# A recommendation tower on one core: who copies the interaction blocks of a pair's first tile out of PSUM

## The chip, the cores and the metric

One core of a Trainium2 chip runs the whole kernel. The metric is device microseconds of one execution. The engines that matter are TensorE (PE in the profile; PEld is its weight load), VectorE (DVE), ScalarE (ACT) and GpSimd (POOL), which run side by side and meet only at semaphores. Each engine takes its own instructions strictly in the written order.

## The reference

```python
e = jnp.stack([tbl_0[ids[:, 0]], ..., tbl_26[ids[:, 26]]], axis=1)      # 2048 x 27 x 128
z = einsum('bnd,bmd->bnm', e, e)[:, i, j]                               # i < j: 351 products
h = jnp.concatenate([z, dense_ctx], axis=1)                             # 2048 x 367
h = jnp.maximum(h @ W_top1 + b_top1, 0.0)                               # 512
h = jnp.maximum(h @ W_top2 + b_top2, 0.0)                               # 256
y = h @ W_top3                                                          # 1
```

27 tables are looked up for each of 2048 samples, all pairs of the 27 vectors of a sample are multiplied, and a three-layer network gives one number. All in fp32.

## The kernel before

The 2048 samples are 16 tiles of 128, worked in 8 pairs (`PAIRS`) of an A tile (s = 0) and a B tile (s = 1). Pair 0 is written out ahead of a loop, pairs 1 to 6 run in the loop (`Fori`), and pair 7 is written out behind it.

**Lookups.** Seventeen tables are gathered row by row by GpSimd's indirect DMAs (L229); TensorE transposes four of them at a time (`transpose(s, k, g)`, L259, turns A0 to A4 and B0 to B4). Ten small tables stay in SBUF: VectorE writes a one-hot matrix (`compare(k, g)`, L483) and TensorE multiplies it with the table (`look_up`, L244, turns S0, S2, ... S8 of two tables each). The products of all fifteen turns of a pair share three PSUM banks (`ps_t`), and ScalarE copies each turn into `emb` (`copy_tile`, L373; `copy_small`, L366). A bank may be written again only when its last turn has been copied out: `TURN_BANK` says that S0 of the next pair uses the bank of B1, B3 that of B0, and B4 that of B2.

**Products.** A pair's 256 samples are four units of 64: units 0 and 1 are tile A, units 2 and 3 tile B. `multiply(u, g)` (L269) does one 27 x 27 product per sample into `ps_g[u % 2]`, so unit u needs the bank that unit u - 2 has left. The 64 products lie in four groups of 16 samples (four partition groups of a bank). Leaving it is `copy_blocks` (L135): four copies for each group of 16. Before the change ScalarE copies groups 2 and 3 (eight copies) and VectorE groups 0 and 1 (eight copies) of every unit, each from its own `unit(u, g)`. Then ScalarE rounds the unit for the matmuls (`split_high`, L386) and VectorE takes the rest (`split_low`, L506).

**Network.** TensorE does `layer1` (L283) and `layer2` (L291) of the pair before between the lookups; ScalarE takes layer 1 out (`layer1_act`, L390), VectorE layer 2 (`score`, L511, L514).

**Order around the change.** It is written out by hand. TensorE: `multiply(2, g-1)`, `multiply(3, g-1)`, lookups 2 and 3, then layer 1 and lookups 4 to 9 interleaved, `layer2(0)`, B0, `multiply(0, g)`, `layer2(1)`, B1, `multiply(1, g)`, B2, lookups 0 and 1 of the next pair, B3, B4. ScalarE's part of it is `tile_b`: copy B0, unit 0, copy B1, `split_high(0)`, unit 1, copy B2, `split_high(1)`, copy B3, copy B4. So the lookup of S0 waits for ScalarE's copy of B1, B4 for its copy of B2, and `multiply(2, g)` for its copy of B4 (L263). In pair 7 there are no lookups 0 and 1 between B2 and B3.

Of the kernel before, what the change touches and what calls it, by code (L numbers as in the profile page):

```python
# [17 lines left out]
QUADS = P // QUAD  # L18
# [3 lines left out]
UNITS = WIDE // UNIT  # L22
# [16 lines left out]
def turn_slots(k):  # L39
    return min(4, LARGE - 4 * k)  # L40


def turns_until(name, g):
    return (g + 1) * PAIR_TURNS + TURN_ORDER.index(name) + 1
# [11 lines left out]
def tower(nc, ids, ids_small, large_tables, small_tables, ctx_t, w1, w1_sides, b1, w2, b2, w3, out):  # L56
# [3 lines left out]
    with ExitStack() as stack:  # L60
# [3 lines left out]
        def sem(name):  # L64
            return stack.enter_context(nc.semaphore(name))
# [53 lines left out]
        unit_out_act = sem("unit_out_act")  # L119
        unit_out_dve = sem("unit_out_dve")  # L120
# [9 lines left out]
        def copy_blocks(copy, u, which, done):  # L130
            for j in which:
                for q in range(QUADS):
                    n = min(SLOT, FEATURES - q * SLOT)
                    b = u * UNIT + j * SETS
                    last = copy(inter[QUAD * q:QUAD * q + FEATURES, 0:n, b:b + SETS],  # L135
                                ps_g[u % 2][QUAD * j:QUAD * j + FEATURES, :, q * SLOT:q * SLOT + n]
                                .rearrange("p c m -> p m c"))
            last.then_inc(done, 1)

        def unit_of(u):  # L140
            return slice(u * UNIT, (u + 1) * UNIT)
# [6 lines left out]
        def chunks_of(table, k):  # L148
            return table[:, CHUNK_AT[k]:CHUNK_AT[k + 1], :].rearrange("p c d -> p (c d)")

        def staged(k):
            return stage[:, k % STAGES, 0:TABLE_CHUNKS[k] * DIM]
# [82 lines left out]
        def _(pe):  # L235
# [26 lines left out]
            def multiply(u, g):  # L262
                pe.wait_ge(turn_out, turns_until("A4" if u < UNITS // 2 else "B4", g))  # L263
                pe.wait_ge(unit_out_act, g * UNITS + (u + 1))
                pe.wait_ge(unit_out_dve, g * UNITS + (u + 1))
                for c in range(SETS):
                    for j in range(QUADS):
                        one = emb[:, u * UNIT + j * SETS + c, 0:FEATURES]
                        last = nc.tensor.matmul(ps_g[u % 2][QUAD * j:QUAD * j + FEATURES, c, 0:FEATURES],  # L269
                                                one, one, start=True, stop=True)  # L270
                last.then_inc(unit_done, 1)
# [81 lines left out]
            g = PAIRS - 1  # L353
# [8 lines left out]
        @block.scalar  # L362
        def _(act):
            def copy_small(k, g):
                act.wait_ge(looked_up, g * SMALL + (k + 4))
                nc.scalar.copy(emb[:, :, LARGE + k:LARGE + k + 2],  # L366
                               ps_t[TURN_BANK[f"S{k}"]][:, :].rearrange("p (f b) -> p b f", f=2)
                               ).then_inc(turn_out, 1)

            def copy_tile(s, k, g):  # L370
                n = turn_slots(k)
                act.wait_ge(transposed, g * (2 * TURNS) + (s * TURNS + k + 1))
                nc.scalar.copy(emb[:, s * P:(s + 1) * P, 4 * k:4 * k + n],  # L373
                               ps_t[TURN_BANK["AB"[s] + str(k)]][:, 0:n * P].rearrange("p (f b) -> p b f", f=n)
                               ).then_inc(turn_out, 1)

            def unit(u, g):
                act.wait_ge(unit_done, g * UNITS + (u + 1))
                copy_blocks(nc.scalar.copy, u, (2, 3), unit_out_act)

            def split_high(u, g):
                if u == 0:
                    act.wait_ge(ctx_in, 16 * g + 16)
                act.wait_ge(unit_out_act, g * UNITS + (u + 3))
                act.wait_ge(unit_out_dve, g * UNITS + (u + 3))
                nc.scalar.copy(inter_h[:, :, unit_of(u)], inter[:, :, unit_of(u)]).then_inc(inter_high, 1)  # L386

            def layer1_act(c, g):
                act.wait_ge(layer1_done, g * H_CHUNKS + (c + 1))
                nc.scalar.activation(hid1[:, c, :], ps_h[c % 2][:, 0:WIDE], ACT.Relu,  # L390
                                     bias=b1_sb[:, c:c + 1]).then_inc(layer1_out, 1)

            def high_table(n):
                act.wait_ge(table_in[n], 16)
                nc.scalar.copy(chunks_of(table_h, n), staged(n)).then_inc(table_high, 1)

            def high_weights(j):
                act.wait_ge(w1_in[j], 16)
                nc.scalar.activation(w1_sb[:, j, :], stage_w1(j), ACT.Copy, scale=sides[:, 0, j:j + 1]
                                     ).then_inc(w1_high, 1)  # L400

            def tile_b(g):
                copy_tile(1, 0, g)
                unit(0, g)
                copy_tile(1, 1, g)
                split_high(0, g)
                unit(1, g)
                copy_tile(1, 2, g)
                split_high(1, g)
                copy_tile(1, 3, g)  # L410
                copy_tile(1, 4, g)

            def last_units(g):
                unit(2, g)
                split_high(2, g)
                unit(3, g)
                split_high(3, g)

            def pair(g):
                last_units(g - 1)  # L420
                copy_small(0, g)
                copy_small(2, g)
                copy_tile(0, 0, g)
                layer1_act(0, g - 1)
                copy_tile(0, 1, g)
                layer1_act(1, g - 1)
                copy_small(4, g)
                layer1_act(2, g - 1)
                copy_tile(0, 2, g)
                layer1_act(3, g - 1)  # L430
                copy_small(6, g)
                copy_tile(0, 3, g)
                copy_small(8, g)
                copy_tile(0, 4, g)
                tile_b(g)

            act.dma_start(ids_sb[:, 2 * LARGE:], ids[:, 2 * LARGE:]).then_inc(ids_rest, 16)
            act.sem_inc(unit_out_act, 2)
            act.sem_inc(turn_out, PAIR_TURNS)
            act.sem_inc(layer2_out, 2)  # L440
            act.sem_inc(looked_up, 2)
            act.sem_inc(inter_low, UNITS)
            high_table(0)
            high_table(1)
            high_table(2)
            copy_small(0, 0)
            high_table(3)
            high_table(4)
            high_table(5)
            copy_small(2, 0)  # L450
            copy_tile(0, 0, 0)
            high_table(6)
            copy_tile(0, 1, 0)
            high_table(7)
            copy_small(4, 0)
            copy_tile(0, 2, 0)
            high_table(8)
            high_table(9)
            copy_small(6, 0)
            copy_tile(0, 3, 0)  # L460
            copy_small(8, 0)
            copy_tile(0, 4, 0)
            act.wait_ge(inter_zero, 1)
            act.wait_ge(sides_in, 16)
            for j in range(SLOT):
                high_weights(j)
            tile_b(0)
            act.wait_ge(weights_in, 16 * 4)
            with act.Fori(1, PAIRS) as g:
                pair(g)  # L470
            g = PAIRS - 1
            last_units(g)
            for c in range(H_CHUNKS):
                layer1_act(c, g)

        @block.vector
        def _(dve):
# [22 lines left out]
            def unit(u, g):  # L500
                dve.wait_ge(unit_done, g * UNITS + (u + 1))
                copy_blocks(nc.vector.tensor_copy, u, (0, 1), unit_out_dve)
# [14 lines left out]
            def pair(g, final=False):  # L517
                unit(2, g - 1)
                unit(3, g - 1)
                split_low(2, g - 1)  # L520
                split_low(3, g - 1)
                for k in range(4, SMALL):
                    compare(k, g)
                if not final:
                    compare(0, g + 1)
                    compare(1, g + 1)
                unit(0, g)
                score(0, g - 1)
                split_low(0, g)
                unit(1, g)  # L530
                score(1, g - 1)
                if not final:
                    compare(2, g + 1)
                    compare(3, g + 1)
                split_low(1, g)
# [29 lines left out]
            compare(1, 1)  # L565
            for j in range(SLOT):
                split_weights(j)
            unit(0, 0)
            split_low(0, 0)
            unit(1, 0)  # L570
            compare(2, 1)
            compare(3, 1)
            split_low(1, 0)
# [3 lines left out]
            g = PAIRS - 1  # L577
# [77 lines left out]
```

## Time and profile before

| | |
|---|---|
| median of 3 runs | 410.79 us (410.72 to 412.58) |
| the profiled execution | 408.31 us, of it the span 406.5 us |
| TensorE, VectorE, ScalarE, GpSimd busy | 85%, 76%, 44%, 66% of the span |
| one pair of the loop | about 44.0 us |
| granted TensorE clock | 0.962 in the mean, 1.00 in the middle of the loop |

The span starts with the tables' loading (to about 50 us); the pairs follow at 44 us each, and behind the last one the network's layers run alone. GpSimd's share is its issuing of gathers. "issue" is time in which an engine waited for nothing that the profile shows. Matmuls are pipelined: the start of one group, not the modelled end of the last, says when TensorE went on.

### The profile page before, as it was taken

The page shows a single profiled execution, that of the slowest core. Times are in us where ns is not written, and L with a number is a line of the kernel's source. Part 1 is how long each engine was busy: PE and PEld are TensorE (multiplying, and loading weights), DVE is VectorE, ACT ScalarE, POOL GpSimd, SP SyncE. Part 2 cuts the span into 40 slices and gives each one's busy share as a digit, 9 for nine tenths or more (in the row PEclk, how much of TensorE's full clock was granted, in tenths as well). Part 3 has the DMA queues.
Part 4 walks back from the last instruction along what each step waited for, and adds up shares of the span by engine and source line. Part 5 has one row for each costly group of instructions (what it writes and reads, how often), then busy time and mean ns, then how long its engine had stood idle before and what let it go on. Part 6 is the DMA issues. An engine that isn't in the chain of part 4 may idle for free.

```text
span 406.5 us, 14596 instructions
## 1 busy us (share of the span) xinstructions
PE 345.4 (85%) x6288; PEld 325.1 (80%) x6288; DVE 307.8 (76%) x436; ACT 180.1 (44%) x458; POOL 267.2 (66%) x280
## 2 busy tenths in 40 slices
PE   0775656799889999899989998999999997999566
PEld 0665646699779998899879988899889986999565
DVE  5799887667599687987798679967898778863731
ACT  2354173532347236631555335722663155523731
POOL 6788777777777777777777777777777777500000
PEclk9999898599999999999999999999999999999869
DMA  7997269433422432333333342354233333200000
GB/s 171 271 278 276 52 187 98 102 89 84 94 67 74 98 94 62 81 94 86 82 78 81 87 94 63 78 99 94 63 79 94 85 83 81 56 0 4 3 2 1
DMA packets 24232, 37.23 MB, mean 92 GB/s; under 512 B 6672, under 2 KB 17552, under 8 KB 24208
## 3 DMA queue, kind: packets, MB, share of 16 engines
q1 hardware_dynamic: 15360, 18.92, 19.3%
q0 software_dynamic: 8704, 17.84, 18.7%
q8 instruction: 18, 0.29, 0.3%
q10 hardware_dynamic: 144, 0.12, 0.1%
q14 instruction: 6, 0.05, 0.0%
HBM read 36.85 MB, written 0.01 MB: 91 GB/s over the span
## 4 chain that ended last, share of the span: by engine, by line
PE 56%; DVE 25%; issue 10%; ACT 6%; DMA 1%; DVEq 0%; SPq 0%; ACTq 0%
PE ps_t L244 26%; DVE onehot L483 16%; PE ps_h L283 12%; PE ps_g L269 8%; PE ps_h L291 7%; DVE inter L135 5%; PE ps_t L259 3%; ACT inter L135 3%; DVE table_l L491 1%; ACT inter_h L386 1%; ACT emb L373 1%; DVE inter_l L506 1%; DMA hid<-w 1%; DVE hid L511 1%; DVE hid L514 0%
## 5 line engine op out<-in xcount | busy, mean ns | idle before, releaser
L229 POOL DMA_INDIRECT rows<-tbl,ids_sb x272 | 266.3, 979 | 84.0 <-issue 81.4
L483 DVE TENSOR_TENSOR onehot<-ids_wide,ps_rows 128x2048 fp32r<-128x2048 int32 (+1 forms) x80 | 190.0, 2391 | 41.3 <-PE ps_t L244 37.0
L244 PE MATMUL ps_t<-onehot,table_h 128*128 128x256 f32 x672 | 174.8, 297 | 29.8 <-DVE table_l L491 14.8
L244 PE MATMUL ps_t<-onehot,table_l 128*128 128x256 f32 x672 | 169.7, 290 | 0.0
L244 PEld LDWEIGHTS ps_t<-onehot,table_h 128*128 128x128 f32 x672 | 133.5, 199 | 34.3 <-issue 20.6
L244 PEld LDWEIGHTS ps_t<-onehot,table_l 128*128 128x128 f32 x672 | 133.7, 199 | 0.0
L135 DVE COPY inter<-ps_g 27x112 f32<-27x112 f32 (+1 forms) x256 | 67.1, 262 | 33.4 <-PE ps_g L269 30.1
L135 ACT COPY inter<-ps_g 27x112 f32<-27x112 f32 (+1 forms) x256 | 62.0, 242 | 42.7 <-PE ps_g L269 39.8
L269 PE MATMUL ps_g<-emb 128*27 128x27 f32 x4096 | 55.1, 197 | 22.6 <-issue 10.9
L269 PEld LDWEIGHTS ps_g<-emb 128*27 128x27 f32 x4096 | 46.8, 107 | 32.9 <-issue 28.3
L366 ACT COPY emb<-ps_t 128x512 f32<-128x512 f32 x40 | 31.5, 803 | 67.4 <-PE ps_t L244 67.2
L373 ACT COPY emb<-ps_t 128x512 f32<-128x512 f32 (+1 forms) x80 | 43.7, 556 | 21.7 <-PE ps_t L259 21.3
L259 PE MATMUL ps_t<-ident,rows 128*128 128x128 f32 x272 | 41.7, 274 | 1.8 <-ACT emb L373 1.8
L390 ACT ACTIVATE hid<-ps_h,b_sb 128x256 f32<-128x256 f32 x32 | 15.2, 476 | 62.3 <-PE ps_h L283 62.3
L283 PE MATMUL ps_h<-inter_h,w_sb 128*128 128x256 f32 x224 | 33.9, 292 | 3.6 <-ACT inter_h L386 3.6
L259 PEld LDWEIGHTS ps_t<-ident,rows 128*128 128x128 f32 x272 | 31.7, 141 | 3.7 <-issue 2.0
L283 PEld LDWEIGHTS ps_h<-inter_h,w_sb 128*128 128x128 f32 x224 | 30.3, 197 | 3.7 <-issue 3.7
L283 PE MATMUL ps_h<-inter_l,w_sb 128*128 128x256 f32 x224 | 32.8, 286 | 0.0
L291 PE MATMUL ps_h<-w_sb,hid 128*128 128x256 f32 x128 | 30.9, 386 | 0.6 <-ACT hid L390 0.6
L283 PEld LDWEIGHTS ps_h<-inter_l,w_sb 128*128 128x128 f32 x224 | 29.7, 193 | 0.0
L291 PEld LDWEIGHTS ps_h<-w_sb,hid 128*128 128x128 f32 x128 | 23.1, 190 | 3.6 <-ACT hid L390 0.8
L506 DVE TENSOR_TENSOR inter_l<-inter,inter_h 128x448 fp32r<-128x448 f32 x32 | 20.0, 625 | 5.1 <-ACT inter_h L386 4.9
(22 smaller groups left out, 71.7 us busy)
## 6 DMA issues: line engine op xcount, KB each, us to landing
ids_wide<-ids_small SPq DMA_DIRECT2D x80, 128.0 KB, 3.3
rows<-tbl,ids_sb POOLq DMA_INDIRECT x272
stage<-small SPq DMA_DIRECT2D x8, 512.0 KB, 9.0
stage<-small SPq DMA_DIRECT2D x2, 640.0 KB, 6.3
hid<-w SPq DMA_DIRECT2D x5, 256.0 KB, 6.7
w_sb<-w SPq DMA_DIRECT2D x2, 256.0 KB, 7.2
w_sb<-w SPq DMA_DIRECT2D x1, 512.0 KB, 4.4
inter<-dense_ctx SPq DMA_DIRECT2D x8, 32.0 KB
```

Source lines behind the costliest of these rows:

```text
L135: last = copy(inter[QUAD * q:QUAD * q + FEATURES, 0:n, b:b + SETS], ps_g[u % 2][QUAD * j:QUAD * j + FEATURES, :, q * SLOT:q * SLOT + n] .r ...
L229: nc.gpsimd.indirect_dma_start(rows[:, s, i, :], None, large_tables[i], bass.IndirectOffsetOnAxis(ap=ids_sb[:, t * LARGE + i:t * LARGE + i ...
L244: last = nc.tensor.matmul(to, part[:, CHUNK_AT[k] + c, :], onehot[:, k % 2, c, :], start=(c == 0 and part is table_h), stop=(c == TABLE_CH ...
L259: last = nc.tensor.transpose(bank[:, i * P:(i + 1) * P], rows[:, s, 4 * k + i, :], ident[:, :])
L269: last = nc.tensor.matmul(ps_g[u % 2][QUAD * j:QUAD * j + FEATURES, c, 0:FEATURES], one, one, start=True, stop=True)
L283: last = nc.tensor.matmul(ps_h[c % 2][:, 0:WIDE], w1_sb[:, j, c * P:(c + 1) * P], part[:, j, :], start=(j == 0 and part is inter_h), stop= ...
L291: last = nc.tensor.matmul(ps_h[s][:, 0:HID2], hid1[:, j, s * P:(s + 1) * P], w2_sb[:, j, :], start=(j == 0), stop=(j == H_CHUNKS - 1))
L366: nc.scalar.copy(emb[:, :, LARGE + k:LARGE + k + 2], ps_t[TURN_BANK[f"S{k}"]][:, :].rearrange("p (f b) -> p b f", f=2)).then_inc(turn_out, 1)
L373: nc.scalar.copy(emb[:, s * P:(s + 1) * P, 4 * k:4 * k + n], ps_t[TURN_BANK["AB"[s] + str(k)]][:, 0:n * P].rearrange("p (f b) -> p b f", f ...
L390: nc.scalar.activation(hid1[:, c, :], ps_h[c % 2][:, 0:WIDE], ACT.Relu, bias=b1_sb[:, c:c + 1]).then_inc(layer1_out, 1)
L483: nc.vector.tensor_tensor(onehot[:, k % 2, 0:n, :], ids_wide[:, k % IDS, :].unsqueeze(1).to_broadcast([P, n, WIDE]), ps_rows[:, first:firs ...
L506: nc.vector.tensor_tensor(inter_l[:, :, unit_of(u)], inter[:, :, unit_of(u)], inter_h[:, :, unit_of(u)].bitcast(fp32), ALU.subtract).then_ ...
```

## The change

For units 0 and 1 (tile A) ScalarE copies all four groups, sixteen copies a unit, and VectorE's `unit(0, g)` and `unit(1, g)` go. Units 2 and 3 stay shared. The waits follow: `multiply(0)` and `multiply(1)` still wait for both engines to have left units 2 and 3 of the pair before, `multiply(2)` and `multiply(3)` for ScalarE alone, and `split_high` waits for VectorE's semaphore only in units 2 and 3.

```diff
             def multiply(u, g):
                 pe.wait_ge(turn_out, turns_until("A4" if u < UNITS // 2 else "B4", g))
                 pe.wait_ge(unit_out_act, g * UNITS + (u + 1))
-                pe.wait_ge(unit_out_dve, g * UNITS + (u + 1))
+                if u < UNITS // 2:
+                    pe.wait_ge(unit_out_dve, g * (UNITS // 2) + (u + 1))
...
             def unit(u, g):
                 act.wait_ge(unit_done, g * UNITS + (u + 1))
-                copy_blocks(nc.scalar.copy, u, (2, 3), unit_out_act)
+                copy_blocks(nc.scalar.copy, u, range(QUADS) if u < UNITS // 2 else (2, 3), unit_out_act)
...
                 act.wait_ge(unit_out_act, g * UNITS + (u + 3))
-                act.wait_ge(unit_out_dve, g * UNITS + (u + 3))
+                if u >= UNITS // 2:
+                    act.wait_ge(unit_out_dve, g * (UNITS // 2) + (u + 1))
...
                     compare(1, g + 1)
-                unit(0, g)
                 score(0, g - 1)
                 split_low(0, g)
-                unit(1, g)
                 score(1, g - 1)
```

In pair 0, ahead of the loop, `unit(0, 0)` and `unit(1, 0)` leave VectorE's list too.

ScalarE, in the loop, from the wait for unit 0 on. Before (L378 is the wait for the products, L135 are the copies, L373 the copy of B1, L386 `split_high(0)`):

```order
L378 ISA
L135 COPY inter<-ps_g 27x7x16 x3
L135 COPY inter<-ps_g 27x6x16
L135 COPY inter<-ps_g 27x7x16 x3
L135 COPY inter<-ps_g 27x6x16
L372 REGISTER_ALU
L373 COPY emb<-ps_t 128x128x4
L383 ISA
L384 REGISTER_ALU
L386 CAST inter_h<-inter 128x7x64
```

The same place after the change, up to the copy of B1 (L374 there):

```order
L379 ISA
L135 COPY inter<-ps_g 27x7x16 x3
L135 COPY inter<-ps_g 27x6x16
L135 COPY inter<-ps_g 27x7x16 x3
L135 COPY inter<-ps_g 27x6x16
L135 COPY inter<-ps_g 27x7x16 x3
L135 COPY inter<-ps_g 27x6x16
L135 COPY inter<-ps_g 27x7x16 x3
L135 COPY inter<-ps_g 27x6x16
L373 REGISTER_ALU
L374 COPY emb<-ps_t 128x128x4
```

Eight copies more stand ahead of the copy of B1, and as many, in unit 1, ahead of the copy of B2.

VectorE, in the loop, behind the comparison for table 1 of the next pair. Before (L501 is the wait for unit 0, L511 and L514 `score(0)`, L506 `split_low(0)`):

```order
L501 ISA
L135 COPY inter<-ps_g 27x7x16 x3
L135 COPY inter<-ps_g 27x6x16
L135 COPY inter<-ps_g 27x7x16 x3
L135 COPY inter<-ps_g 27x6x16
L510 ISA
L511 TENSOR_TENSOR hid<-ps_h,b_sb 128x256
L513 REGISTER_ALU
L514 ISA
L514 SCALAR_TENSOR_TENSOR hid,y_sb<-hid,w_sb 128x256
L506 TENSOR_TENSOR inter_l<-inter,inter_h 128x7x64
```

After the change (L513 and L516 are `score(0)`, L508 `split_low(0)`):

```order
L512 ISA
L513 TENSOR_TENSOR hid<-ps_h,b_sb 128x256
L515 REGISTER_ALU
L516 ISA
L516 SCALAR_TENSOR_TENSOR hid,y_sb<-hid,w_sb 128x256
L507 ISA
L508 TENSOR_TENSOR inter_l<-inter,inter_h 128x7x64
```

The eight copies are gone, the rest keeps its order; unit 1 likewise. TensorE's instructions keep their order throughout.

## Rows read from the trace of the kernel before

**Rows 1.** Page, part 1: busy us (share of the span) xinstructions.

```profile
PE 345.4 (85%) x6288; PEld 325.1 (80%) x6288; DVE 307.8 (76%) x436; ACT 180.1 (44%) x458; POOL 267.2 (66%) x280
```

**Rows 2.** Page, part 4: the chain that ended last, by engine.

```profile
PE 56%; DVE 25%; issue 10%; ACT 6%; DMA 1%; DVEq 0%; SPq 0%; ACTq 0%
```

**Rows 3.** One pair by windows: us, PE, PEld, DVE, ACT, POOL busy, PEclk, DMA.

```profile
205.00:249.00 44.00, 41.97 (x789) 39.50 (x788) 36.03 (x55) 20.47 (x55) 33.34 (x36) 1.00 0.35 83
```

**Rows 4.** TensorE's waits in that pair: us in total, times, longest.

```profile
PE ps_g L269 <- ACT emb L373: 1.0, 1, 1.0
PE ps_t L244 <- DVE onehot L483: 0.3, 1, 0.3
```

**Rows 5.** ScalarE from `multiply(0)` to B4: start us, us, instructions [idle before].

```profile
241.85 2.02 ACT L135 COPY inter<-ps_g 27x112 f32<-27x112 f32 x8 [1.62 <-PE ps_g L269]
243.90 0.59 ACT L373 COPY emb<-ps_t 128x512 f32<-128x512 f32 x1
244.38 0.57 ACT L386 CAST inter_h<-inter 128x448 fp32r<-128x448 f32 x1
245.80 2.02 ACT L135 COPY inter<-ps_g 27x112 f32<-27x112 f32 x8 [0.85 <-PE ps_g L269]
247.85 0.59 ACT L373 COPY emb<-ps_t 128x512 f32<-128x512 f32 x1
250.33 0.86 ACT L373 COPY emb<-ps_t 128x512 f32<-128x512 f32 x2 [1.43 <-PE ps_t L259]
```

**Rows 6.** TensorE in the same stretch: the first matmul of S0, and multiply(2).

```profile
245.78 0.36 PE L244 MATMUL ps_t<-onehot,table_h 128*128 128x256 f32 x1
...
251.45 2.51 PE L269 MATMUL ps_g<-emb 128*27 128x27 f32 x185 [1.04 <-ACT emb L373]
```

**Rows 7.** Page, part 5: the unit copies by engine: busy, mean ns | idle.

```profile
L135 DVE COPY inter<-ps_g 27x112 f32<-27x112 f32 (+1 forms) x256 | 67.1, 262 | 33.4 <-PE ps_g L269 30.1
L135 ACT COPY inter<-ps_g 27x112 f32<-27x112 f32 (+1 forms) x256 | 62.0, 242 | 42.7 <-PE ps_g L269 39.8
```

**Rows 8.** Timeline at unit 2, pair of rows 3: ScalarE, VectorE, then TensorE's lookup 4.

```profile
209.54 2.02 ACT L135 COPY inter<-ps_g 27x112 f32<-27x112 f32 x8 [2.33 <-PE ps_g L269]
...
209.88 4.41 DVE L135 COPY inter<-ps_g 27x112 f32<-27x112 f32 x16
...
218.40 0.38 PE L244 MATMUL ps_t<-onehot,table_h 128*128 128x256 f32 x1 [0.30 <-DVE onehot L483]
```

**Rows 9.** Timeline, pair 0: ScalarE's unit 0, copy of B1, TensorE's S0.

```profile
57.77 2.02 ACT L135 COPY inter<-ps_g 27x112 f32<-27x112 f32 x8
59.81 0.59 ACT L373 COPY emb<-ps_t 128x512 f32<-128x512 f32 x1
...
60.45 0.58 PE L244 MATMUL ps_t<-onehot,table_h 128*128 128x256 f32 x1 [3.88 <-ACT emb L373]
```

**Rows 10.** Timeline, pair 1: ScalarE's unit 0, and TensorE's multiply(2).

```profile
109.66 2.02 ACT L135 COPY inter<-ps_g 27x112 f32<-27x112 f32 x8 [2.99 <-PE ps_g L269]
...
119.75 0.45 PE L269 MATMUL ps_g<-emb 128*27 128x27 f32 x35 [1.05 <-ACT emb L373]
```

**Rows 11.** Timeline, pair 7: ScalarE's unit 0, and TensorE's multiply(2).

```profile
374.73 2.02 ACT L135 COPY inter<-ps_g 27x112 f32<-27x112 f32 x8 [0.63 <-PE ps_g L269]
...
382.37 2.45 PE L269 MATMUL ps_g<-emb 128*27 128x27 f32 x195 [0.92 <-ACT emb L373]
```

**Rows 12.** Timeline, TensorE at the loop's entry and exit.

```profile
71.08 2.23 PE L269 MATMUL ps_g<-emb 128*27 128x27 f32 x127 [2.25 <-issue]
...
343.79 1.12 PE L269 MATMUL ps_g<-emb 128*27 128x27 f32 x65 [1.87 <-issue]
```

**Rows 13.** TensorE alone by windows: us, busy (x), PEclk, DMA share, GB/s.

```profile
31.75:33.60 1.85, 0.00 (x0) 1.00 1.04 368
...
343.80:347.00 3.20, 3.20 (x75) 0.50 0.27 71
```

More of the change, by code:

```diff
@@ L567, in _ @@
                 split_weights(j)
-            unit(0, 0)
             split_low(0, 0)
-            unit(1, 0)
             compare(2, 1)
```

## The prediction, written before the changed kernel ran

> **What bounds the kernel now.** I read the busy shares first: TensorE is busy for 85% of the span, VectorE for 76%, ScalarE for 44% [rows 1]. Then the chain that ended last: 56% of it is TensorE and 25% VectorE, only 6% ScalarE [rows 2]. By these two views ScalarE has room and VectorE is short of it. Averages can mislead here, so the next view is one pair by windows: in 44.0 us TensorE is busy for 41.97, VectorE for 36.03, ScalarE for 20.47 [rows 3]. Nearly nothing is left to win on TensorE: its waits in that pair are 1.0 us for ScalarE, ahead of `multiply(2)`, and 0.3 us for VectorE's one-hot [rows 4]. So VectorE, though long in the chain, costs TensorE 0.3 us a pair, and freeing it can give about that.
>
> The stretch that decides is the one from `multiply(0)` to `multiply(2)`, where ScalarE's list runs: unit 0, copy of B1, `split_high(0)`, unit 1, copy of B2, `split_high(1)`, copies of B3 and B4 [rows 5]. TensorE's lookup of S0 needs B1's bank, B4 needs B2's, `multiply(2)` needs all of B. In rows 5 ScalarE idles 0.85 us and 1.43 us in the stretch; TensorE waits only at its end, 1.04 us [rows 6].
>
> **ScalarE's longer list, in the loop.** Eight copies take 2.05 us from their start to the next instruction (241.85 to 243.90) [rows 5], so sixteen take 4.10. The copy of B1 takes 0.48 to the next start (243.90 to 244.38) and ends after 0.59; `split_high` is 0.57, with 0.02 us behind it as between the other instructions. From the start of unit 0 to the end of the copy of B4, with nothing waited for, that is 4.10 + 0.48 + 0.59 + 4.10 + 0.48 + 0.59 + 0.86 = 11.20 us. TensorE starts 0.26 us behind the copy of B4 (250.33 + 0.86 = 251.19, `multiply(2)` at 251.45) [rows 5, 6]. So `multiply(2)` comes at 241.85 + 11.20 + 0.26 = 253.31 and not at 251.45: 1.86 us later. Does ScalarE really wait for nothing in between? S0 now starts at 241.85 + 4.10 + 0.59 + 0.24 = 246.78, where it started at 245.78: a new TensorE wait of 1.0 us. Unit 1's products were there at 245.80, ScalarE comes to them at 247.02, so its 0.85 us of idle time is gone. B3 follows the two lookups (before, B3's copy began at 250.33), so it would be ready at about 251.3; ScalarE comes to it at 241.85 + 2 x (4.10 + 0.48 + 0.59) = 252.19. So the 1.43 us of idle time go too: 4.10 us of added copies minus 2.28 us of idle time, 1.8 us, is the same slip by the other way. TensorE has no other work to put there, since its list is fixed. Pairs 2 to 6 pay it: 5 x 1.86 = 9.3.
>
> **The other pairs.** Pair 0: the copy of B1 moves by the eight copies ahead of it, 2.05 us, and S0 starts 0.05 us behind its end [rows 9], so +2.05 (unit 1's copies lie beside the lookups that follow). Pair 1: the products are late there, unit 0 starts at 109.66; 109.66 + 11.20 + 0.26 = 121.12 against 119.75 [rows 10]: +1.37. Pair 7 has no lookups between B2 and B3, so less covers the copies: 374.73 + 11.20 + 0.06 (TensorE followed 0.06 us behind ScalarE there) = 385.99 against 382.37 [rows 11]: +3.62. All of it sets the end, since units 2 and 3, layer 1 and layer 2 of the last pair only follow.
>
> **VectorE's shorter list.** Sixteen copies a pair go, 16 x 0.262 us = 4.2 us [rows 7], with their wait. It then stands ready when `multiply(2)` is done: ScalarE took unit 2 at 209.54, VectorE at 209.88, 0.34 us late, and all that follows on VectorE (the copies of units 2 and 3, the two subtractions, the comparison for table 4) runs on to TensorE's wait of 0.30 us at lookup 4 [rows 8]. That wait goes: -0.30 in pairs 2 to 6, -1.5 in all. What is late next there is TensorE itself. In pairs 1 and 7 TensorE arrives there late already, so nothing is won. Copying unit 0 and unit 1 by one engine also lets `score` start sooner, which hides behind TensorE's work: nothing.
>
> **Waits.** The changed conditions ask for nothing later than before: `multiply(2)` and `multiply(3)` wait for ScalarE's units 0 and 1, done long before them in its list. SyncE's queue waits for `split_low`, GpSimd's for transposes; the rows of the gathers are fetched most of a pair ahead, so both move along with the pair and cost nothing; if that cover were gone, it would show as a TensorE wait for a DMA, of which rows 4 have none.
>
> **Sum.** 9.3 + 2.05 + 1.37 + 3.62 - 1.5 = +14.8 us. On the profiled execution that is 408.3 + 14.8 = 423.1; the three runs' median stands 2.5 us above that execution, so 410.8 + 14.8 = 425.6, and 425.5 is what I say.
>
> **Bounds of the unknown.** No row shows ScalarE copying a unit with VectorE wholly away from it. At 209.54 it began 0.34 us before VectorE did and took 2.02 us, as at 241.85 [rows 5, 8], so I take the same duration; if the sharing did cost it something, VectorE's pace is no guide and I bound it at 5% of sixteen copies, 0.2 us a unit: -3 us. The Trainium skill ("PSUM — Partial Sum Buffer", Specifications) says that ScalarE and VectorE can read PSUM in parallel at full bandwidth where no bank collides. By that rule two engines halve the time and one alone gets nothing back, which speaks against this change; rows 5 and 8 agree, as far as they go. TensorE stands for 2.25 us in the loop's entry and 1.87 us at its exit with nothing to wait for ("issue") [rows 12]; work that is late might find those stops shorter, at most by the slip ahead of each, 2.05 and 1.86: -3.9 us. On the upper side pair 0's lookups may start in a slow clock, up to +1.
>
> **Rivals.**
> (a) The clock falls in the new gaps. In front of `multiply(2)` TensorE now waits for B2's copy, does B4, and waits again, some 1.9 us of standing in about 2.3. Behind the 1.87 us stop at the loop's exit the granted clock was 0.50 (1.2 GHz) for 3.20 us [rows 12, 13]; against it, a stop of 1.85 us between lookups went by at 1.00 [rows 13]. Where the clock falls, TensorE loses at most half of those 3.20 us, 1.6, and less where `multiply` is not held by the clock: 0.8 in the middle. In all seven gaps: +5.6, 431; with the full price 436.7. The Trainium skill ("TensorE: Matmul & The Clock Gate", "What's actually happening") has it that activity is what releases the throttle, so gaps in dense work would be paid twice; this trace shows both outcomes.
> (b) The stops at the loop's entry and exit swallow the slip ahead of them: 425.6 - 3.9 = 421.7, with faster copies 418.7. For it: the entry's stop comes right after the new wait. Against: it is not known that its cause runs on while TensorE waits.
> (c) Not slower: ScalarE, alone at the bank, copies so quickly that its list fits under TensorE's. It decides at the point where the 11.20 us shrink to 9.34 (251.45 - 0.26 - 241.85), that is, where thirty-two copies lose 1.86 us, 58 ns each of the 256 from one start to the next. With all slips hidden only TensorE's wait for VectorE is left to win: 410.8 - 1.5 = 409.3. That is within 0.5% of before; over 0.5% faster it could only be by the scatter of the runs on top. For it: the busy shares [rows 1] and VectorE's 25% of the chain [rows 2]. Against: the mean of ScalarE's 256 copies is 242 ns, whoever copies beside it [rows 7].
> (d) Half of (c): copies about 30 ns faster, so that the slips halve to 8.2 us: 410.8 + 8.2 - 1.5 = 417.5.
>
> **How the numbers follow.** Forecast, +14.8 with its small bounds (422 to 428): 0.67. Rival (a): 0.12. Rival (b): 0.12. Rival (d): 0.04. Rival (c): 0.05, of it 0.03 within 0.5% and 0.02 faster. The range runs from 418, where (b) and (d) end, to 433, inside (a). Faster by over 0.5% (about what runs of this kernel can tell from no change): 0.02; within it: 0.03; slower: 0.95.
>
> **What would show it.** Right: ScalarE's runs of L135 in tile A as x16 with about 4.07 us; a TensorE wait of about 1.0 us for ScalarE's copy ahead of S0's first matmul; two waits ahead of `multiply(2)`, around B4; no idle time on ScalarE from unit 0 to the copy of B4; TensorE's wait for the one-hot at lookup 4 gone; pairs of about 45.6 us (44.0 + 1.86 - 0.30); VectorE busy 4.2 us less a pair, and the TensorE sum the same. Wrong: pairs that stay at 44 us; sixteen copies well under 3.9 us; granted clock at 0.50 in the loop's middle; stops at the loop's entry and exit that shrink by as much as TensorE came late.

## The result and the profile after

The changed kernel's median is 417.91 us over 5 runs (414.26 to 420.1), the kernel before, on the same occasions, 410.72 (408.33 to 412.58); the ratio is 1.0198, with a 95% interval of 1.0151 to 1.0245. A later repetition (e1 below) gave 1.0216 (1.019 to 1.0241). The change makes the kernel about 2% slower. The first series' medians are 7.2 us apart, and the two ratios stand for 8 to 9 us, where the prediction said 14.8.

The profiled execution took 414.26 us, of it a span of 412.4. Page, part 1 and the chain that ended last:

```profile
PE 348.9 (85%) x6288; PEld 325.1 (79%) x6288; DVE 274.8 (67%) x308; ACT 209.3 (51%) x586; POOL 265.7 (64%) x280
...
PE 59%; ACT 17%; DVE 12%; issue 8%; DMA 3%; ACTq 0%; SPq 0%; DVEq 0%
```

VectorE is busy 33 us less (128 instructions gone), ScalarE 29 us more, and ScalarE's part of the chain went from 6% to 17% [rows 1, 2]. A ScalarE that is busy for half the span sets the pace of part of every pair. Where that is, its timeline shows, from `multiply(0)` on in one pair (start us, us, what):

```profile
242.46 4.03 ACT L135 COPY inter<-ps_g 27x112 f32<-27x112 f32 x16 [1.65 <-PE ps_g L270]
246.51 0.59 ACT L374 COPY emb<-ps_t 128x512 f32<-128x512 f32 x1
247.00 0.57 ACT L388 CAST inter_h<-inter 128x448 fp32r<-128x448 f32 x1
247.46 4.02 ACT L135 COPY inter<-ps_g 27x112 f32<-27x112 f32 x16
251.51 0.59 ACT L374 COPY emb<-ps_t 128x512 f32<-128x512 f32 x1
251.99 0.57 ACT L388 CAST inter_h<-inter 128x448 fp32r<-128x448 f32 x1
252.46 0.87 ACT L374 COPY emb<-ps_t 128x512 f32<-128x512 f32 x2
```

No row but the first has idle time ahead of it; before, there were 0.85 and 1.43 us of it [rows 5]. TensorE in the same stretch: the first matmul of S0, the transpose of B4, `multiply(2)`.

```profile
247.23 0.38 PE L244 MATMUL ps_t<-onehot,table_h 128*128 128x256 f32 x1 [0.36 <-ACT emb L374]
...
252.15 0.33 PE L259 MATMUL ps_t<-ident,rows 128*128 128x128 f32 x1 [0.39 <-ACT emb L374]
...
253.47 0.31 PE L270 MATMUL ps_g<-emb 128*27 128x27 f32 x16 [1.00 <-ACT emb L374]
```

Each of the three now waits for ScalarE's copy of a turn (L374), where only the last did [rows 4, 6]. `multiply(2)` comes 253.47 - 242.46 = 11.01 us behind unit 0, before 251.45 - 241.85 = 9.60. On VectorE the subtraction of unit 0 now waits long for ScalarE, unit 2 is taken at once, and the comparison for table 4 follows:

```profile
202.36 0.63 DVE L508 TENSOR_TENSOR inter_l<-inter,inter_h 128x448 fp32r<-128x448 f32 x1 [6.60 <-ACT inter_h L388]
...
210.14 2.19 DVE L135 COPY inter<-ps_g 27x112 f32<-27x112 f32 x8 [0.91 <-PE ps_g L270]
```

The one-hot wait of lookup 4 [rows 8] is gone from pairs 2 to 6.

Both kernels were profiled twice (before: the first profile and e5; after: the first and e1). Cut at the same events, with `multiply(2, g)` meaning its start in pair g, in us:

| stretch | predicted | first pair of profiles | e1 against e5 |
|---|---|---|---|
| start to `multiply(2, 1)` | +3.4 | 118.68 - 119.75 = -1.1 | 121.16 - 119.79 = +1.4 |
| five pairs, to `multiply(2, 6)` | +7.8 | 224.76 - 219.53 = +5.2 | 224.81 - 219.49 = +5.3 |
| to unit 0 of pair 7 | 0 | 33.85 - 35.45 = -1.6 | 33.32 - 34.50 = -1.2 |
| unit 0 to `multiply(2, 7)` | +3.6 | 10.90 - 7.64 = +3.3 | 10.89 - 7.64 = +3.3 |
| behind it | 0 | 24.21 - 24.13 = +0.1 | 23.92 - 24.28 = -0.4 |
| span | +14.8 | +5.9 | +8.4 |

The loop and pair 7 repeat to 0.1 us. What differs between executions lies around the loop's entry and exit, and there, and in the loop, lies what the prediction had wrong.

### The profile page after: what moved, and what is told of

It is laid out like the page before. It is cut to its first block, busy times and chain, and to the rows that moved or that the text cites. A ratio compares the mean times of both kernels' runs of the same rounds, so it can differ in the third digit from the quotient of the medians.

```text
span 412.4 us, 14569 instructions
## 1 busy us (share of the span) xinstructions
PE 348.9 (85%) x6288; PEld 325.1 (79%) x6288; DVE 274.8 (67%) x308; ACT 209.3 (51%) x586; POOL 265.7 (64%) x280
## 4 chain that ended last, share of the span: by engine, by line
PE 59%; ACT 17%; DVE 12%; issue 8%; DMA 3%; ACTq 0%; SPq 0%; DVEq 0%
PE ps_t L244 29%; PE ps_h L284 14%; ACT inter L135 13%; PE ps_g L270 10%; DVE onehot L485 9%; PE ps_h L292 4%; PE ps_t L259 3%; ACT inter_h L388 2%; DMA stage<-small 2%; ACT emb L374 1%; DVE table_l L493 1%; DVE inter L135 1%; DMA hid<-w 1%; DVE inter L561 0%; ACT w_sb L401 0%
## 5 line engine op out<-in xcount | busy, mean ns | idle before, releaser
L485 DVE TENSOR_TENSOR onehot<-ids_wide,ps_rows 128x2048 fp32r<-128x2048 int32 (+1 forms) x80 | 190.1, 2392 | 43.6 <-PE ps_t L244 39.7
L135 ACT COPY inter<-ps_g 27x112 f32<-27x112 f32 (+1 forms) x384 | 92.6, 241 | 34.3 <-PE ps_g L270 30.1
L270 PEld LDWEIGHTS ps_g<-emb 128*27 128x27 f32 x4096 | 45.9, 107 | 30.3 <-issue 25.4
L508 DVE TENSOR_TENSOR inter_l<-inter,inter_h 128x448 fp32r<-128x448 f32 x32 | 19.9, 626 | 56.6 <-ACT inter_h L388 56.4
L259 PE MATMUL ps_t<-ident,rows 128*128 128x128 f32 x272 | 43.5, 278 | 7.4 <-ACT emb L374 7.4
L374 ACT COPY emb<-ps_t 128x512 f32<-128x512 f32 (+1 forms) x80 | 43.7, 558 | 11.2 <-PE ps_t L259 10.8
L135 DVE COPY inter<-ps_g 27x112 f32<-27x112 f32 (+1 forms) x128 | 33.5, 262 | 13.9 <-PE ps_g L270 12.3
```

What stands on the lines that cost most here:

```text
L259: last = nc.tensor.transpose(bank[:, i * P:(i + 1) * P], rows[:, s, 4 * k + i, :], ident[:, :])
L374: nc.scalar.copy(emb[:, s * P:(s + 1) * P, 4 * k:4 * k + n], ps_t[TURN_BANK["AB"[s] + str(k)]][:, 0:n * P].rearrange("p (f b) -> p b f", f ...
L485: nc.vector.tensor_tensor(onehot[:, k % 2, 0:n, :], ids_wide[:, k % IDS, :].unsqueeze(1).to_broadcast([P, n, WIDE]), ps_rows[:, first:firs ...
L508: nc.vector.tensor_tensor(inter_l[:, :, unit_of(u)], inter[:, :, unit_of(u)], inter_h[:, :, unit_of(u)].bitcast(fp32), ALU.subtract).then_ ...
```

## The experiments

All ran in 6 to 12 timed runs beside the kernel before. Theory S says that ScalarE's list from unit 0 to the copy of B4 is what TensorE waits for.

### e1 and e5: both kernels once more

> The changed kernel once more, to see which parts of its profile are the same in every execution. Theory S (ScalarE's list from unit 0 to the copy of B4 is what TensorE waits for in each pair): multiply(2) follows ScalarE's unit 0 by 11.0 us in every pair of the loop and by 10.9 in pair 7, pairs last 45.0 to 45.2 us, ratio 1.015 to 1.025. Rival C (the granted clock falls in the new gaps, and that is the loss): the loss goes with the number of windows at 0.50 and the chain from unit 0 to multiply(2) differs from pair to pair. Rival L (the stops at the loop's entry and exit swallow the slip ahead of them): the stops at the entry again add up to about 2.5 us, against 5.1 in the kernel before; if they are scatter, they lie anywhere from 2 to 5.

> The kernel before once more. Theory S: pairs of 44.0 us and multiply(2) 9.6 us behind unit 0, the same in every pair. Rival L (the changed kernel's stops at the loop's entry shrank because its work came late): the stops behind multiply(2, 0) add up to about 5.1 us again; if they are scatter, they lie anywhere from 2 to 5. Ratio 1.00 within 0.004.

Measured: e1 418.14 us, 1.0216 (1.019 to 1.0241); e5 409.72, 0.9995 (0.9972 to 1.0019). In e1 the times from unit 0 to `multiply(2)` in pairs 2 to 6 are 10.99, 10.99, 11.00, 11.00 and 10.90, in e5 9.59, 9.59, 9.58, 9.59 and 9.39. Theory S holds as it stands. As to the clock, these are e1's five pairs by windows (us, then PE, PEld, DVE, ACT and POOL busy, PEclk, DMA share, GB/s), the first and the third, and below them one pair of the first profile after:

```profile
121.16:165.87 44.71, 42.50 (x787) 39.41 (x787) 31.91 (x37) 24.07 (x71) 34.04 (x36) 1.00 0.34 82
...
210.92:255.99 45.07, 42.32 (x787) 39.36 (x787) 31.95 (x37) 24.08 (x71) 34.10 (x37) 1.00 0.36 82
```

```profile
208.23:253.47 45.24, 42.96 (x786) 40.36 (x787) 31.91 (x37) 24.23 (x71) 34.26 (x37) 0.96 0.33 82
253.47:298.53 45.06, 42.30 (x786) 39.33 (x787) 31.94 (x37) 24.10 (x71) 34.08 (x37) 1.00 0.34 82
```

In one pair of the ten the clock fell, behind the new waits: 0.54 in the mean of 3.5 us. TensorE was then in `multiply(2)` and `multiply(3)`, which hardly got longer by it (3.94 us for the two, 3.87 in the next pair); the lookups of tables 2 and 3 behind them took 4.58 us, not 4.09, and as some of that was taken up by slack, the pair is 0.18 us longer than the next. So rival C, the prediction's (a), is real but small, and e1 has the loop's whole loss with the clock at 1.00 in all five pairs: the clock is not its cause. The stops at the entry sum to 3.35 us in e1 and 4.09 in e5 (2.47 and 5.06 in the first profiles), which by itself tells neither side of rival L; e6 does.

### e2: ScalarE's longer list alone

```diff
             def unit(u, g):            # ScalarE, kernel before
                 act.wait_ge(unit_done, g * UNITS + (u + 1))
+                if u < UNITS // 2:
+                    copy_spare(nc.scalar.copy, u, (2, 3))      # the same blocks, into inter_l
                 copy_blocks(nc.scalar.copy, u, (2, 3), unit_out_act)
```

> The kernel before, with VectorE's copies kept, but ScalarE copies its own two groups of units 0 and 1 twice (the first time into inter_l, where split_low writes over it), so that its list is as long as in the changed kernel and VectorE's as in the kernel before. Theory S: multiply(2) again 11.0 us behind unit 0, TensorE's one-hot wait of 0.3 to 0.6 at lookup 4 still there, pairs about 45.4, ratio 1.022 to 1.028 (the changed kernel's plus 0.35 us in five pairs). Rival V (a good part of the loss is that VectorE's list was changed, its split_low standing ahead of the score and the comparisons and waiting for a later split_high): most of the loss goes, ratio under 1.012. Rival C: as the changed kernel.

Measured: 422.26 us, 1.032 (1.0283 to 1.0356): slower than expected, and slower than the changed kernel. ScalarE and the one-hot wait that is still there:

```profile
245.10 2.02 ACT L135 CAST inter_l<-ps_g 27x112 fp32r<-27x112 f32 x8 [1.49 <-PE ps_g L278]
247.13 2.02 ACT L144 COPY inter<-ps_g 27x112 f32<-27x112 f32 x8
249.17 0.59 ACT L382 COPY emb<-ps_t 128x512 f32<-128x512 f32 x1
249.65 0.57 ACT L397 CAST inter_h<-inter 128x448 fp32r<-128x448 f32 x1
250.25 2.02 ACT L135 CAST inter_l<-ps_g 27x112 fp32r<-27x112 f32 x8
```

```profile
221.78 0.39 PE L253 MATMUL ps_t<-onehot,table_h 128*128 128x256 f32 x1 [0.22 <-DVE onehot L494]
```

The list from unit 0 to `multiply(2)` is 256.44 - 245.10 = 11.34 us here, the five pairs last 228.37 us (45.67 each). The added ScalarE copies alone make the whole loss and more: +1.78 us a pair over e5, where the changed kernel has +1.06 (e1's 44.96 against 43.90). With VectorE's copies in place ScalarE's eight still take 2.02 us, and sixteen without it 4.02, so VectorE at the same bank does not slow ScalarE. Rival V falls: keeping VectorE's list as it was saves nothing. The expectation had 45.4 us a pair. The list is 0.34 us longer than in e1, nearly all of it in the step behind `split_high(0)` (0.60 against 0.46) and the one ahead of `multiply(2)` (0.30 against 0.14); e10 looks at these.

### e3: VectorE's shorter list alone

```diff
-                copy_blocks(nc.scalar.copy, u, range(QUADS) if u < UNITS // 2 else (2, 3), unit_out_act)
+                copy_blocks(nc.scalar.copy, u, (2, 3), unit_out_act)
```

> The changed kernel, with ScalarE copying only groups 2 and 3 of units 0 and 1; groups 0 and 1 of tile A are copied by nobody, so this part of the products is left out. VectorE's list is the changed kernel's, ScalarE's that of the kernel before. Theory S: multiply(2) about 9.5 us behind unit 0 as in the kernel before, the one-hot wait at lookup 4 gone, pairs about 43.65 (44.0 - 0.35), ratio 0.994 to 0.998. Rival V: slower than the kernel before, by 0.5% or more.

Groups 0 and 1 of tile A are then copied by nobody; this run leaves that part of the products out. Measured: 408.82 us, 0.9966 (0.9938 to 0.9994). The sign and place are as Theory S has them (no one-hot wait at lookup 4; from `multiply(2)` to the next unit 0 five pairs sum to 170.31 us, e5 171.75), but a pair lasts 43.77 us, not 43.65: 0.13 less than in e5. Part is taken back by TensorE itself. `multiply(1)` in e5, and then in e3:

```profile
243.84 1.64 PE L269 MATMUL ps_g<-emb 128*27 128x27 f32 x128
```

```profile
243.96 1.88 PE L270 MATMUL ps_g<-emb 128*27 128x27 f32 x128
```

The 128 small matmuls carry stops of about 0.2 us for which the profile names no releaser, one in the 1.64, two in the 1.88. Their number changed though TensorE's matmuls did not; why, no run shows. So `multiply(2)` comes 9.73 us behind unit 0 here, not the 9.5 expected.

### e4 and e11: three groups for ScalarE, one for VectorE

```diff
-                copy_blocks(nc.scalar.copy, u, (2, 3), unit_out_act)
+                copy_blocks(nc.scalar.copy, u, (1, 2, 3) if u < UNITS // 2 else (2, 3), unit_out_act)
...
-                copy_blocks(nc.vector.tensor_copy, u, (0, 1), unit_out_dve)
+                copy_blocks(nc.vector.tensor_copy, u, (0,) if u < UNITS // 2 else (0, 1), unit_out_dve)
```

> The kernel before, with ScalarE copying groups 1 to 3 (twelve copies) of units 0 and 1 and VectorE group 0 (four). Theory S has a threshold: in the loop ScalarE idled 2.28 us between unit 0 and the copy of B4, and eight copies more take 2.0, so multiply(2) stays about 9.6 us behind unit 0, with ScalarE idle 0.2 to 0.6 us before the copy of B3; pair 7, which has less idle time, loses 1.2 us; VectorE gives back 0.15 to 0.35 in five pairs: ratio 0.997 to 1.002. Rival, a loss in proportion to the copies moved: half of the changed kernel's, ratio 1.010.

> e4 once more, on the chip of e9, since its gain (0.9946) is near what the runs can tell: ratio 0.992 to 0.998; the stops at the loop's entry end at 75.4 to 77.7 us into the span, as in all ten profiles so far, wherever multiply(2, 0) begins.

Measured: e4 408.26 us, 0.9946 (0.9914 to 0.9978); e11 410.03, 1.0004 (0.9963 to 1.0046). Both lie outside what was expected of them, e4 below 0.997 and e11 above 0.998, but the loss in proportion (1.010) is out. ScalarE in e4, and TensorE's `multiply(2)`:

```profile
242.30 3.01 ACT L135 COPY inter<-ps_g 27x112 f32<-27x112 f32 x12 [1.49 <-PE ps_g L269]
245.33 0.58 ACT L373 COPY emb<-ps_t 128x512 f32<-128x512 f32 x1
245.81 0.57 ACT L386 CAST inter_h<-inter 128x448 fp32r<-128x448 f32 x1
246.58 3.02 ACT L135 COPY inter<-ps_g 27x112 f32<-27x112 f32 x12 [0.20 <-PE ps_g L269]
249.62 0.58 ACT L373 COPY emb<-ps_t 128x512 f32<-128x512 f32 x1
250.10 0.57 ACT L386 CAST inter_h<-inter 128x448 fp32r<-128x448 f32 x1
251.10 0.87 ACT L373 COPY emb<-ps_t 128x512 f32<-128x512 f32 x2 [0.43 <-PE ps_t L259]
```

ScalarE still idles 0.20 and 0.43 us, so it waits for TensorE and not the reverse. `multiply(2)` comes 252.22 - 242.30 = 9.92 us behind unit 0, not the 9.6 expected, as `multiply(1)` took 1.98 us here and 1.64 in e5; that is TensorE's own time, as in e3. The pairs did not get longer: 43.64 us in e4 and 44.04 in e11, e5 43.90. So half of the copies moved cost the loop nothing that these two runs show, and with the other half a pair lasts 44.96 us (e1), 0.9 to 1.3 more. That is the threshold. Pair 7, which has less idle time, loses: unit 0 to `multiply(2, 7)` is 384.31 - 375.30 = 9.01 us, before 7.64. The gain in e4 did not repeat: the pairs of e11, the same program, lasted 0.40 us longer, with a one-hot wait of about 0.25 us back at lookup 4. The pairs do not settle the time either: the profiled execution of e4, with the shorter pairs, took 410.40 us, that of e11 409.46. The rest lies around the loop. The last stop at the entry of e11 ended at 77.42, within the expected bounds. So three groups are no different from two within what two series can tell.

### e6: pair 0 as before

ScalarE's and VectorE's `unit(0, 0)` and `unit(1, 0)` share two and two, VectorE counting on a semaphore of its own, for which TensorE waits ahead of the loop; all else is the changed kernel.

```diff
-            tile_b(0)
+            tile_b(0, True)                        # ScalarE: groups 2 and 3 only
...
+            unit(0, 0, shared_out_dve)             # VectorE: groups 0 and 1
             split_low(0, 0)
+            unit(1, 0, shared_out_dve)
```

> The changed kernel, with pair 0 (ahead of the loop) still shared between ScalarE and VectorE as in the kernel before. Prediction's sum: 2.05 us less than the changed kernel, ratio 1.015. Rival L (the entry's stops swallow pair 0's slip): no less at all, 1.018 to 1.022, and the stops at the entry add up to about 5 us again.

Measured: 419.38 us, 1.0222 (1.0184 to 1.0259): nothing saved. TensorE at the loop's entry in the changed kernel, and then in e6 (`multiply(2, 0)` and `multiply(3, 0)` with their stops):

```profile
69.49 1.33 PE L270 MATMUL ps_g<-emb 128*27 128x27 f32 x103 [0.94 <-ACT emb L374]
71.57 2.11 PE L270 MATMUL ps_g<-emb 128*27 128x27 f32 x128 [0.75 <-issue]
75.40 0.37 PE L270 MATMUL ps_g<-emb 128*27 128x27 f32 x25 [1.72 <-issue]
```

```profile
66.89 1.58 PE L271 MATMUL ps_g<-emb 128*27 128x27 f32 x103 [0.93 <-ACT emb L376]
71.73 2.08 PE L271 MATMUL ps_g<-emb 128*27 128x27 f32 x128 [3.27 <-issue]
75.84 0.52 PE L271 MATMUL ps_g<-emb 128*27 128x27 f32 x25 [2.03 <-issue]
```

With pair 0 shared, `multiply(2, 0)` begins 2.60 us earlier, and the stops grow from 2.47 to 5.30 us. Over all thirteen profiles of this study `multiply(2, 0)` begins anywhere from 66.9 to 70.9 us, and the last of the stops ends between 75.4 and 77.7. Whatever TensorE needs there comes at its own time. This is rival (b) of the prediction, shown for the entry and for the slip of pair 0. What it is that comes, the profile doesn't say.

### e7: pair 7 as before

```diff
-            with act.Fori(1, PAIRS) as g:
+            with act.Fori(1, PAIRS - 1) as g:
                 pair(g)
             g = PAIRS - 1
+            pair(g, True)                          # ScalarE: groups 2 and 3 only; VectorE likewise
```

> The changed kernel, with pair 7 (behind the loop) shared as in the kernel before; ScalarE's loop then ends one pair earlier too. Theory S: multiply(2, 7) comes 7.6 us behind unit 0 and not 10.9, so 3.3 us less than the changed kernel, ratio about 1.012. If the tail hides part of it: over 1.015.

Measured: 414.40 us, 1.0103 (1.0059 to 1.0148), 3.7 us under e1's median. Unit 0 to `multiply(2, 7)` takes 387.42 - 379.50 = 7.92 us, 0.3 more than expected and 3.0 less than in the changed kernel. The ratio is 0.011 under e1's, 4.6 us, and 3.0 lies within what the two intervals can tell; the table's last stretch is as long after as before. So pair 7's slip is paid, and nothing behind it is seen to hide it.

### e8: the same copies, between the copies that TensorE waits for

```diff
                 copy_tile(1, 0, g)
-                unit(0, g)
+                act.wait_ge(unit_done, g * UNITS + 1)
+                copy_blocks(nc.scalar.copy, 0, (0, 1), None)
                 copy_tile(1, 1, g)
+                copy_blocks(nc.scalar.copy, 0, (2, 3), unit_out_act)
                 split_high(0, g)
-                unit(1, g)
+                act.wait_ge(unit_done, g * UNITS + 2)
+                copy_blocks(nc.scalar.copy, 1, (0, 1), None)
                 copy_tile(1, 2, g)
-                split_high(1, g)
+                copy_blocks(nc.scalar.copy, 1, (2,), None)
                 copy_tile(1, 3, g)
                 copy_tile(1, 4, g)
+                copy_blocks(nc.scalar.copy, 1, (3,), unit_out_act)
+                split_high(1, g)
```

> The changed kernel (ScalarE alone copies tile A), but ScalarE's list is reordered: unit 0's first two groups, copy of B1, its last two, split_high(0), unit 1's first two groups, copy of B2, one group, copies of B3 and B4, the last group, split_high(1). The copies are as many as in the changed kernel, only what TensorE waits for stands ahead of them. Theory S: TensorE's wait ahead of S0 goes, multiply(2) comes 9.6 to 9.8 us behind unit 0, VectorE's 0.35 us stays won, pairs 43.6 to 43.9, ratio 0.993 to 1.001. Rival C or a plain price per ScalarE copy: ratio stays at 1.015 or more.

Measured: 412.79 us, 1.0061 (1.0038 to 1.0085). Some two thirds of the loss go with no copy taken off ScalarE: the price was the place in the list, not the copies. What now stands behind the copy of B4 is a group's four copies (1.0 us) and also `split_high(1)` (some 0.5 us), which stood ahead of it in the kernel before too; what each brought was not tried apart. The rest is partly in pair 7, which I had left out of the expectation: nothing there stands between B2 and B3, so the copies ahead of them show. ScalarE in pair 7, and TensorE's `multiply(2, 7)`:

```profile
374.73 1.99 ACT L135 COPY inter<-ps_g 27x112 f32<-27x112 f32 x8 [0.63 <-PE ps_g L271]
...
380.33 1.99 ACT L135 COPY inter<-ps_g 27x112 f32<-27x112 f32 x8
382.33 0.59 ACT L375 COPY emb<-ps_t 128x512 f32<-128x512 f32 x1
```

```profile
384.86 0.86 PE L271 MATMUL ps_g<-emb 128*27 128x27 f32 x54 [1.36 <-ACT emb L375]
```

That is 10.13 us, 2.5 more than before. The loop's pairs last 44.03 us, 0.13 over e5 and outside the 43.6 to 43.9 expected: `multiply(2)` comes 9.92 us behind unit 0, 0.3 more than before, since the group put ahead of B3's copy makes that copy late (250.65).

### e9: three groups, pair 7 as before

```diff
-                copy_blocks(nc.scalar.copy, u, (2, 3), unit_out_act)
+                copy_blocks(nc.scalar.copy, u, (1, 2, 3) if u < UNITS // 2 and not final else (2, 3), unit_out_act)
```

VectorE takes what is left, one group or, in pair 7, two.

> e4 (ScalarE three groups, VectorE one, of units 0 and 1), but pair 7, behind the loop, shared two and two as in the kernel before. In e4 multiply(2) of pair 7 came 9.0 us behind unit 0, against 7.6 in the kernel before. Theory S: it comes 7.6 us behind again and the loop stays as in e4 (43.6 to 43.7 us a pair), so 1.4 us less than e4: ratio 0.988 to 0.993. Rival (what pair 7 loses is hidden by the tail): as e4, 0.995.

Measured: 408.50 us, 0.9982 (0.9949 to 1.0016). `multiply(2, 7)` comes 382.12 - 374.49 = 7.63 us behind unit 0, as expected, and the pairs last 43.71; but the expected ratio was missed. On the same occasion e11, which differs from it in pair 7 alone, has a median 1.5 us longer (410.03), about the 1.4 us that Theory S gives; the two intervals overlap, so the time agrees and does not prove it. No kernel of this study is shown to be faster than the kernel before by more than such a series can tell.

### e10: the waits that had gone, put back

```diff
-                if u < UNITS // 2:
-                    pe.wait_ge(unit_out_dve, g * (UNITS // 2) + (u + 1))
+                pe.wait_ge(unit_out_dve, g * (UNITS // 2) + (u + 1 if u < UNITS // 2 else 2))
...
-                if u >= UNITS // 2:
-                    act.wait_ge(unit_out_dve, g * (UNITS // 2) + (u + 1))
+                act.wait_ge(unit_out_dve, g * (UNITS // 2) + (u + 1 if u >= UNITS // 2 else 2))
```

> The changed kernel, with waits for VectorE's semaphore put back where the change took them out (multiply(2), multiply(3), split_high(0), split_high(1)), on a count that is long reached. Theory W (the prediction's chain was 0.46 us too long a pair because a wait that is taken out shortens the step, although it never held anything up: 0.12 us at multiply(2), 0.13 at each split_high): multiply(2) comes 11.3 to 11.4 us behind unit 0 in place of 11.0, split_high to the next copy 0.59 in place of 0.46, ratio 1.023 to 1.028. Rival: 11.0 and 0.46 stay, and the short steps have another cause.

Measured: 418.82 us, 1.0249 (1.0192 to 1.0306). ScalarE, and `multiply(2)`:

```profile
249.47 0.57 ACT L386 CAST inter_h<-inter 128x448 fp32r<-128x448 f32 x1
249.94 4.00 ACT L135 COPY inter<-ps_g 27x112 f32<-27x112 f32 x16
...
254.92 0.86 ACT L373 COPY emb<-ps_t 128x512 f32<-128x512 f32 x2
```

```profile
256.02 1.17 PE L269 MATMUL ps_g<-emb 128*27 128x27 f32 x89 [1.08 <-ACT emb L373]
```

Half of Theory W holds. The gap between the copy of B4 and `multiply(2)` is 256.02 - 255.78 = 0.24 us again, against 0.14 in the changed kernel and 0.26 before: a wait that never holds anything up costs TensorE 0.1 us where it stands on the path. On ScalarE the step behind `split_high(0)` stays 0.47, so its shortness has another cause, and `multiply(2)` comes 11.06 us behind unit 0, not 11.3 to 11.4. The step is 0.46 or 0.47 where unit 1's copies begin with group 0, as in the changed kernel and e10, and 0.59 or more where they begin with group 1 or 2, as in e2, e4 and e11. In e6 both stand in one profile: 0.59 in pair 0, which is shared, and 0.46 or 0.47 behind it. Where the rounding follows a unit's copies directly, as behind `split_high(2)` and in e8, it is 0.59 too. That is an observation, and was not tried by itself. The time's interval holds the expectation's 1.023 and e1's 1.0216 alike; the pairs (45.12 us, e1 44.96) are the better evidence.

## Why the prediction was right or wrong

**The place and the sign: right.** The views were read to the right end: the busy shares spoke for the change, and the list of one stretch against it. ScalarE's row of idle times, 0.85 and 1.43 us, is the whole capacity that it had to give there; e2 (all of the loss without VectorE's part) and e4 (none of it seen in the loop with half the copies) show both sides of that.

**The loop's chain: right in mechanism, too long.** The prediction put 11.20 + 0.26 = 11.46 us from unit 0 to `multiply(2)`; it is 11.01. Term by term: sixteen copies 4.05 and not 4.10 (twice, 0.10); the step of `split_high` 0.46 and 0.47 and not 0.59 (0.25); the step from the copy of B4 to `multiply(2)` 0.14 and not 0.26 (0.12, of it 0.10 by the wait that the change took out, e10). So a pair's slip is 1.4 us and not 1.86. The 0.59 was taken as the cast's duration and a gap, but rows that run on without a wait can overlap, and only the distance from start to start is a step. The trace before had each of the two steps once without a wait, `split_high(0)` in pair 0 and `split_high(1)` in pair 7:

```profile
60.32 0.57 ACT L386 CAST inter_h<-inter 128x448 fp32r<-128x448 f32 x1
60.91 2.02 ACT L135 COPY inter<-ps_g 27x112 f32<-27x112 f32 x8
...
380.98 0.56 ACT L386 CAST inter_h<-inter 128x448 fp32r<-128x448 f32 x1
381.45 0.86 ACT L373 COPY emb<-ps_t 128x512 f32<-128x512 f32 x2
```

By starts the second is 0.47, as it came, and the prediction could have had it. The first is 0.59, as the prediction had it; that it came as 0.46 no row of the trace before showed, and its cause is open (e10). The wait ahead of S0 came as 0.36 to 0.71 us in pairs 3 to 6 and not at all in pairs 1 and 2, not as 1.0.

**VectorE's term: right in mechanism, its size partly luck.** It was put at 0.30 in five pairs, 1.5. From `multiply(2)` to the next unit 0 five pairs of e1 are shorter than those of e5 by 1.8 us (171.75 to 169.93), and the wait at lookup 4 is gone. But the 0.30 was the wait of one pair: over the five pairs the waits of the kernel before are 0.25, 0.59, 0.30, 0.55 and 0.57, 2.3 us together, of which not all came back.

**Pair 7: right.** +3.62 predicted, +3.3 measured, and e7 gets 3.0 of it back.

**Pairs 0 and 1: wrong.** "+2.05" and "+1.37" were added as if they reached the end; to `multiply(2, 1)` the two pairs of profiles give -1.1 and +1.4 in place of +3.4. Pair 0's slip is there (S0 comes 61.97 - 57.29 = 4.68 us behind unit 0, before 2.68), but the stops at the loop's entry end no later for it, and e6, which takes it away, saves nothing. The prediction had this as rival (b) with a chance of 0.12 and the argument that its cause was not known to run on; it does. Pair 1's slip lies behind those stops, so they can't take it. It was mis-sized: `multiply(2, 1)` comes 11.0 us behind unit 0, before 10.1, so 0.9 and not 1.37. Whether it reaches the end the runs don't show, as the stretch from the last stop to `multiply(2, 1)` varies by more: 43.28 and 43.99 us after, 43.63 and 42.69 before, 44.04 in e10.

**The loop's exit: perhaps luck.** The stretch up to unit 0 of pair 7 is 1.6 and 1.2 us shorter after than before, and the stop in it is too (1.41 and 0.91 us, before 1.87 and 2.25). This is not shown to be the slip's doing: e10 and e6 have the changed kernel's order in the loop and take 35.61 and 35.19 us for the stretch, like the kernel before (35.45 and 34.50), and e11 and e4, one program whose loop has no slip, take 33.98 and 35.91.

**The sum.** 14.8 predicted; the loop was 2.6 too high (7.8 against 5.2), the front 3.4 against about 0, the exit 0 against -1.4, pair 7 0.3 too high: 14.8 - 2.6 - 3.3 - 1.4 - 0.3 = 7.2, between the 5.9 and 8.4 of the two pairs of profiles. The steps behind this, by size, are the front (a slip added that the entry's stops take) and the loop (three terms too long). The measured 417.91 us lies at the lower edge of the range, by 418, and not in the 422 to 428 of the forecast: the direction and the place were right, the size was half. Without the exit's 1.4 us, which may be luck, it would have been nearer: 8.6 us.

**The rivals on the copies' speed** ((c) and (d)) fall: sixteen copies alone take 4.02 us, about twice the 2.02 of eight beside VectorE. The 417.5 us of (d) came nearest to the time, but by numbers only: it wanted copies faster by some 30 ns each, and from start to start they are faster by 3 (4.05 us for sixteen, not 4.10). As the Trainium skill has it ("PSUM — Partial Sum Buffer", Specifications), the two engines read PSUM in parallel without loss where banks don't collide; here they read different partition groups of one bank, and by these traces VectorE taken away gives nothing back to ScalarE.

## What to carry to other kernels

Before moving work to the engine with the lower busy share, add up its list in the stretch where another engine waits on it, from start to start of its rows: its idle time there is all it can take, and beyond that each microsecond is paid once a round. Where work has to move, put behind the copies that others wait for what nobody waits for soon (e8 got back two thirds of the loss by order alone). And a stop whose end comes at its own time swallows a slip ahead of it, here 2 us: don't add that slip to the end, and don't expect its removal to pay.

## What the runs showed of the hardware that I had not expected

- The stops in TensorE's stream at the entry of the loop end at 75.4 to 77.7 us into the span in thirteen profiles of ten programs, while the work ahead of them ends up to 4 us apart.
- A semaphore wait that is long met costs about 0.1 us on TensorE's path (from ScalarE's copy to `multiply(2)` in the loop mostly 0.24 to 0.26 us in the profiles with it, 0.14 to 0.16 in those without).
- The 128 small matmuls of a `multiply` took mostly 1.6 to 2.1 us in the loop, more where more 0.2 us stops fell into them, and 1.27 for `multiply(0)` of pair 7, outside it. That the same program's pairs lasted 43.64 us in e4 and 44.04 in e11 is not explained by them alone and stays open.
- The granted clock fell to 1.2 GHz behind the new waits in one pair of ten, and the pair was 0.2 us longer: most of the slow time fell on small matmuls, which hardly changed with it (3.94 us for two units, 3.87 in the next pair).
